# First attention: second query tile first, masks before copies; expert stage: first weights by a transfer of SyncE

**Trace summary.** The page is one execution under the profiler, slowest core; times in us unless marked ns, Lnnn a source line. Parts: engine busy times, 40 slices in busy tenths (PEclk is TensorE's granted clock), DMA queues, the critical chain, the costliest instruction groups (busy, mean ns, idle before and its releaser), DMA issues. The chain is left out here.

```text
span 2811.5 us, 72090 instructions
## 1 busy us (share of the span) xinstructions
PE 2346.5 (83%) x21404; PEld 1820.4 (65%) x21404; DVE 1896.4 (67%) x8141; ACT 1388.9 (49%) x3317; POOL 1383.5 (49%) x1580
## 2 busy tenths in 40 slices
PE   6888888778689981869999799958987999999986
PEld 4666666545366660757777577747775777777755
DVE  4666666656488873657888579965655777777746
ACT  2333333322366650546666456635554666666624
POOL 4666666400366654547787365623332554554401
PEclk9999999989799995989999899989998999999978
DMA  2000000033100001220000100000000000000001
GB/s 73 3 0 0 0 0 0 20 80 68 70 2 0 0 22 57 63 84 2 0 0 0 39 2 1 0 0 2 0 0 23 2 0 0 0 0 0 0 1 31
DMA packets 38281, 45.51 MB, mean 16 GB/s; under 512 B 6160, under 2 KB 28777, under 8 KB 37804
## 3 DMA queue, kind: packets, MB, share of 16 engines
q1 hardware_dynamic: 35820, 38.89, 4.9%
q0 software_dynamic: 2304, 4.79, 0.5%
HBM read 36.62 MB, written 9.74 MB: 16 GB/s over the span
## 5 line engine op out<-in xcount | busy, mean ns | idle before, releaser
L1102 POOL TENSOR_TENSOR a_sm<-a_sm,a_top 128x512 f32<-128x512 f32 x512 | 523.5, 1040 | 281.2 <-DVE a_top L900 279.3
L1025 ACT ACTIVATE a_pr<-a_sm 128x512 f32<-128x512 f32 x512 | 315.2, 626 | 239.1 <-POOL a_sm L1102 151.0
L900 DVE CUSTOM_DVE_ANT_0 a_sm<-bank,cst 128x256 f32<-128x256 f32 (+1 forms) x1024 | 300.9, 352 | 106.6 <-PE bank L762 104.5
L776 PE MATMUL bank<-cst,a_pr 128*128 128x128 f32 x2304 | 310.3, 277 | 0.6 <-ACT a_pt L1035 0.3
L2910 POOL TENSOR_TENSOR a_pr<-a_sm,a_rden 128x512 f32<-128x512 f32 x192 | 197.1, 1047 | 228.2 <-DVE a_rden L2696 227.8
L776 PEld LDWEIGHTS bank<-cst,a_pr 128*128 128x128 f32 x2304 | 257.6, 142 | 33.4 <-issue 22.8
L908 DVE COPY a_pt<-bank 128x512 f32<-128x512 f32 x272 | 186.5, 686 | 131.7 <-PE bank L776 131.6
L1035 ACT ACTIVATE a_pt<-bank 128x512 f32<-128x512 f32 x304 | 177.1, 588 | 87.7 <-PE bank L776 83.7
L2670 DVE CUSTOM_DVE_ANT_0 a_sm<-bank,cst 128x256 f32<-128x256 f32 (+1 forms) x512 | 149.8, 353 | 52.4 <-PE bank L2554 45.2
L796 PEld LDWEIGHTS bank<-a_pt,a_v 128*32 128x32 f32 x4608 | 119.0, 109 | 99.8 <-issue 89.0
L796 PE MATMUL bank<-a_pt,a_v 128*32 128x128 f32 x4608 | 155.7, 275 | 17.7 <-issue 6.8
(11 more groups left out here) (493 smaller groups left out, 5971.4 us busy)
## 6 DMA issues: line engine op xcount, KB each, us to landing
f_spread<-gate_rows SPq DMA_DIRECT2D x16, 512.0 KB, 7.1
W<-in_l_w SPq DMA_DIRECT2D x2, 2048.0 KB, 9.8
x_sorted<-in_l_blank SPq DMA_DIRECT2D x4, 660.0 KB, 7.5
f_xin<-x_sorted SPq DMA_DIRECT2D x10, 264.0 KB
X<-in_x SPq DMA_DIRECT2D x4, 512.0 KB, 8.4
a_bias<-bias_rows SPq DMA_DIRECT2D x1, 2048.0 KB, 7.6
X<-y_rows SPq DMA_DIRECT2D x8, 256.0 KB, 4.9
out_x<-X SPq DMA_DIRECT2D x8, 256.0 KB, 2.3
```

The costliest lines, as they stand in the source:

```text
L776: mm = pe.transpose(tbank[j % 2][:, c * P:(c + 1) * P], pr[j][:, c * P:(c + 1) * P], ident)
L900: ins = dve.tensor_tensor_reduce(sm[j][:, m * kw:(m + 1) * kw], sbank[j][:, m * kw:(m + 1) * kw], mk, 1.0, 3.0e38, ALU.add, ALU.min, top[: ...
L1025: act.activation(pr[j][:, :], sm[j][:, :], ACT.Exp, scale=-1.0).then_inc(S["probs"], 1)
L1102: pool.tensor_tensor(whole, whole, top[:, qt, a:a + m].unsqueeze(2).to_broadcast([P, m, kw]), ALU.subtract).then_inc(S["shifted"], 1)
```

**Timings so far.**

| what | value |
|---|---|
| time, median of 3 runs | 2810.99 us (2808.35 to 2811.08) |
| the profiled execution's own time | 2813.41 us |
| its span | 2811.5 us |
| busy share of the span | PE 83%, PEld 65%, DVE 67%, ACT 49%, POOL 49% |
| first attention | about 45 to 566 us of the span |
| expert tiles | first weight copy at 1127.8 us, last at 1219.4 us |
| 256 KB load of y_rows into X, issue to landing | 4.9 us (median) |

**Computes.**

```python
def _L0_attn_ref(x, W_kv, g_kv, W_kdec, W_vdec, W_q, W_qdec, W_krope, W_qrope, W_o):   # 16 heads
    kv_c = x @ W_kv
    kv_c = kv_c * jax.lax.rsqrt(jnp.mean(kv_c * kv_c, axis=-1, keepdims=True) + EPS) * g_kv
    q_c = x @ W_q
    k_content, v = heads(kv_c @ W_kdec, 8), heads(kv_c @ W_vdec, 8)
    q_content = heads(q_c @ W_qdec, 8)
    k_rope, q_rope = heads(x @ W_krope, 32), heads(q_c @ W_qrope, 32)
    q_rope, k_rope = _apply_rope(q_rope, cos, sin), _apply_rope(k_rope, cos, sin)
    q, k = jnp.concatenate([q_content, q_rope], -1), jnp.concatenate([k_content, k_rope], -1)
    scores = jnp.where(causal, jnp.einsum('bhqd,bhkd->bhqk', q, k) / jnp.sqrt(40.0), -jnp.inf)
    out = jnp.einsum('bhqk,bhkd->bhqd', jax.nn.softmax(scores, axis=-1), v)
    return merged(out) @ W_o

def _L1_ffn_ref(x, gate_w, gate_b, w1, b1, w2, b2):          # 8 experts, 2 of them for a token
    ...
    for i in range(E):
        wi = w_flat[:, i:i + 1]
        h = jax.nn.relu(jnp.einsum('nd,hd->nh', x_flat * wi, w1[i]) + b1[i])
        y = jnp.einsum('nh,dh->nd', h, w2[i]) + b2[i]
        out = jnp.where(wi > 0, y, out)
```

**Modification.** In the first attention the two quads of the second query tile go first, and the quad of the first tile last; the projection steps are made in the order q, q, k, k, q, q, k, k, so that the first quad waits for four rotary sums and the second for eight. VectorE masks all four units of a slot and takes a second step out before it copies turned unit 1. In the expert stage SyncE fetches the first weights of each tile from DRAM into one of four buffers, between the loads of the rows; GpSimd's copy is gone.

```diff
-        self.units = [(0, heads, P) for heads in early] + [(1, heads, SEQ) for heads in late]
+        early, late = [(0, heads, P) for heads in early], [(1, heads, SEQ) for heads in late]
+        self.units = late + early if late_first else early + late
...
-        self.first_late = len(early) // 4
+        self.second = len(late if late_first else early) // 4
...
+        def tile_of(e):
+            return e ^ 1 if hd.late_first else e
...
             def scores(i, s):
                 b, q = divmod(s, NQ)
+                steps.wait_q_and_k(pe, S, 2 * i + b, q)
                 if q == 0:
-                    steps.wait_q_and_k(pe, S, 2 * i + b)
...
                     mask(i, s, 1)
                     steps_in(i, s, 0)
-                copies(i, s, (0, 1))
+                if lanes == 1:
+                    copies(i, s, (0, 1))
                 if in_loop(i):
                     mask(i, s, 2)
                     steps_in(i, s, 1)
                     mask(i, s, 3)
-                    if lanes == 2:
+                if lanes == 2:
+                    copies(i, s, (0, 1))
+                    if in_loop(i):
                         steps_in(i, s, 2)
...
-        self.kinds = ["rms", "cq", "ck"] + ["q"] * 4 + ["k"] * 4 + ["v"]
+        self.kinds = ["rms", "cq", "ck"] + ["q", "q", "k", "k"] * 2 + ["v"]
...
+    def wait_q_and_k(self, pe, S, seq, q):
+        if q == 0:
+            pe.wait_ge(S["k_ready"], seq + 1 + CREDIT)
+            pe.wait_ge(S["rope_added"], 8 * seq + 4 + CREDIT)
+            pe.wait_ge(S[self.out_of(1)], self.nth_out(seq, 1) + CREDIT)
+        if q == 1:
+            pe.wait_ge(S["rope_added"], 8 * seq + 8 + CREDIT)
...
-            w1 = [sb(f"w1{i}", [P, BANK]) for i in range(3)]
+            w1 = [sb(f"w1{i}", [P, BANK]) for i in range(4)]
+            w1_in = [sem(f"w1_in{i}") for i in range(4)]
...
-                for G in range(GROUPS):
-                    if G >= 3:
-                        sp.wait_ge(summed, 4 * (G - 2) + CREDIT)
+                def load(G):
                     rows = x_sorted[G * BANK:(G + 1) * BANK, :].rearrange("(t p) d -> p t d", p=P)
                     sp.dma_start(xin[G % 3][:, :, :], rows).then_inc(loaded[G % 3], 16)
+                load(0)
+                for n in range(NT):
+                    if n >= 4:
+                        sp.wait_ge(h_mm, n - 3 + CREDIT)
+                    e = expert(sp, n)
+                    sp.dma_start(w1[n % 4][:, :], core.dram["l1_w1"][:, bass.ds(e * BANK, BANK)]).then_inc(w1_in[n % 4], 16)
+                    if n < 2:
+                        load(n + 1)
+                    elif n >= 7 and n % 4 == 3 and n // 4 + 2 < GROUPS:
+                        sp.wait_ge(summed, n - 3 + CREDIT)
+                        load(n // 4 + 2)
...
-                    for n in behind(0):
-                        if n >= 3:
-                            pool.wait_ge(h_mm, n - 2 + CREDIT)
-                        e = expert(pool, n)
-                        pool.tensor_copy(w1[n % 3][:, :], w("l1_w1")[:, bass.ds(e * BANK, BANK)]).then_inc(w1_copied, 1)
...
-                        pe.wait_ge(w1_copied, n + 1 + CREDIT)
+                        pe.wait_ge(w1_in[n % 4], 16 * (n // 4 + 1) + CREDIT)
```

More of the change, by code:

```diff
@@ L523, with __init__ @@
     H = 16
-    def __init__(self, dv, per, early, late, place, column):
+    def __init__(self, dv, per, early, late, place, column, late_first=False):
         self.dv, self.per, self.place, self.column = dv, per, place, column
@@ L528, in __init__ @@
         self.cols = self.blocks * P
-        self.units = [(0, heads, P) for heads in early] + [(1, heads, SEQ) for heads in late]
+        early, late = [(0, heads, P) for heads in early], [(1, heads, SEQ) for heads in late]
+        self.units = late + early if late_first else early + late
+        self.late_first = late_first
         self.quads = len(self.units) // 4
-        self.first_late = len(early) // 4
+        self.second = len(late if late_first else early) // 4
         self.at = {}
@@ L573 @@
     place=lambda h: (h % 4 * 32, 32, h // 4, h // 4),
-    column=lambda h: (h // 8, h % 4, h // 4 % 2))
+    column=lambda h: (h // 8, h % 4, h // 4 % 2),
+    late_first=True)
 L1_HEADS = Narrow(
@@ L677, in end_of @@
         def end_of(e):
-            return (e // 2) * NQ + (hd.first_late - 1, NQ - 1)[e % 2]
+            return (e // 2) * NQ + (hd.second - 1, NQ - 1)[e % 2]
         def all_quads(eng, slot):
@@ L786, in values @@
                     pe.wait_ge(S[steps.out_of(NS - 1)], total(i, 2 * per_lane, (s // NQ + 1) * per_lane) + CREDIT)
-                if q in (0, hd.first_late):
-                    pe.wait_ge(S["gathered"], total(i, 4, s // NQ * 2 + qt) + CREDIT)
+                if q in (0, hd.second):
+                    pe.wait_ge(S["gathered"], total(i, 4, s // NQ * 2 + (q > 0)) + CREDIT)
                 nb = kw // P
@@ L921, in residual @@
                 dve.wait_ge(S["projected"], 4 * i + e + 1 + CREDIT)
-                epilogue.dve(dve, core, B, S, i, e, x_tile(4 * i + e), YB[:, 0:DM])
+                epilogue.dve(dve, core, B, S, i, e, x_tile(4 * i + tile_of(e)), YB[:, 0:DM])
             def tile_stats(i, e):
@@ L928, in tile_stats @@
                 carry_waits(core, dve)
-                dve.bn_stats(B["stat"][:, :], x_tile(t)).then_inc(S["stats"], 1)
+                dve.bn_stats(B["stat"][:, :], x_tile(4 * i + tile_of(e))).then_inc(S["stats"], 1)
             def tile_aggregate(i, e):
@@ L935, in tile_aggregate @@
                 carry_waits(core, dve)
-                dve.bn_aggr(B["mv"][:, e % 4, :], B["stat"][:, :]).then_inc(S["aggregated"], 1)
+                dve.bn_aggr(B["mv"][:, tile_of(e) % 4, :], B["stat"][:, :]).then_inc(S["aggregated"], 1)
             def keep_moments(i, e):
@@ L1202, in alloc @@
         B["tt"] = [sb(f"tt{i}", [P, 2, SEQ]) for i in range(2)]
-    def wait_q_and_k(self, pe, S, seq):
+    def wait_q_and_k(self, pe, S, seq, q):
+        if q:
+            return
         pe.wait_ge(S["k_ready"], seq + 1 + CREDIT)
@@ L1313, in alloc, with chunk @@
         S["diagonal"] = sem("diagonal")
+    def chunk(self, j):
+        return self.kinds[:j].count(self.kinds[j])
     def copy_x(self, pool, core, B, S, b, seq):
@@ L1337, in pe @@
             return mm
-        c = self.rank(j) % 4 * P
+        c = self.chunk(j) * P
         w = F["q"][:, P + c:P + c + P] if kind == "q" else weight(core, 0, "l0_wkrope")[:, c:c + P]
@@ L1370, in pool @@
             pool.wait_ge(S[self.out_of(j)], self.nth_out(seq, j) + CREDIT)
-            r = self.rank(j)
-            tt = B["tt"][r % 2]
+            tt = B["tt"][self.rank(j) % 2]
             dst = B["q"][b] if kind == "q" else B["kx"][b]
-            pool.tensor_tensor(dst[:, r % 4, :], tt[:, 0, :], tt[:, 1, :], ALU.add).then_inc(S["rope_added"], 1)
+            pool.tensor_tensor(dst[:, self.chunk(j), :], tt[:, 0, :], tt[:, 1, :], ALU.add).then_inc(S["rope_added"], 1)
 def l1_attention(core, ctx, next_weights=()):
@@ L1819, in l1_ffn @@
             y_loaded = [sem(f"y_loaded{i}") for i in range(TILES // 4)]
-            (eps_set, gated, x_turned, x_out, w1_copied, h_mm, hidden, down, biased, summed, stats, moments, std_out, rstd_out,
+            (eps_set, gated, x_turned, x_out, h_mm, hidden, down, biased, summed, stats, moments, std_out, rstd_out,
              y_ready, turned) = [sem(s) for s in (
-                 "eps_set", "gated", "x_turned", "x_out", "w1_copied", "h_mm", "hidden", "down", "biased", "summed", "stats",
+                 "eps_set", "gated", "x_turned", "x_out", "h_mm", "hidden", "down", "biased", "summed", "stats",
                  "moments", "std_out", "rstd_out", "y_ready", "turned")]
@@ L1886, in slot @@
                         for c in range(4):
-                            mm = pe.matmul(HB[n % 2][:, c * P:(c + 1) * P], w1[n % 3][:, c * P:(c + 1) * P], xT[n % 2][:, :],
+                            mm = pe.matmul(HB[n % 2][:, c * P:(c + 1) * P], w1[n % 4][:, c * P:(c + 1) * P], xT[n % 2][:, :],
                                            start=True, stop=True)
```

**Forecast.** TensorE was taken as the first attention's busiest engine (437.78 of 521 us), with the removed waits on its path. 2811 - 48 (attention) - 6 (experts) = 2757 us, range 2735 to 2790.

**After the run.** The kernel now needs 3.0% less time.

The changed kernel takes 2726.84 us (median of 4 runs, 2724.5 to 2728.94) against 2809.98 us before: a ratio of 0.9704, 95% interval 0.9688 to 0.9721. It is 83 us faster, where 54 us were forecast (2757 us).

The account below looks back on a forecast made before the run.

Parts of the forecast that it names:

- the 48 us of the first attention: First attention: gain expected to stay after later copies hold back turns and VectorE gets fuller, about 48 us.
- 57.6 us at most: First attention: ceiling from TensorE's waits for GpSimd's last rotary sum (23.4) and VectorE's step take-outs (17.2, 17.0).
- The waits for the step: First attention: TensorE waits 32 times until VectorE takes a projection step out of its bank, 17.2 and 17.0 us.
- About 10 us: First attention: deduction because the later copy can hold back third and fourth turns and VectorE gets fuller.
- the part for the sequence boundary: First attention: TensorE's wait for GpSimd's last rotary sum at 15 sequence boundaries goes, 23.4 us together.
- The expert stage: GpSimd's 0.62 us copy goes; TensorE's 0.29 us idle per tile may close, at most 11.6 us, 6 net.
- The feared lateness of the fetches: Expert stage: weight fetches of 256 KB land late and hold each of 40 tiles by about 1 us.
- The strongest way to the other side: Late fetches add 40 us, stalled turns leave attention 25 us of gain: 2826 us; slower given 0.06.

**Why the change gained more than predicted.**

The change made the kernel 83 us faster (2809.98 to 2726.84 us); 54 us were forecast, 48 in the first attention and 6 in the expert stage. The direction and the places were right. The size of the attention's part was not.

**Main cause.** VectorE works its queue in order. In the first attention the copy of turned unit 1 stood in it at a point where TensorE had not yet turned the unit. Before one such copy in the trace VectorE idled 1.80 us, with the masks of units 2 and 3 and a projection step behind the copy; over the stage it idled 81.1 us ahead of its copies of turned units, and 5.5 us once masks and step went first. With this one order changed and nothing else the kernel took 2744.45 instead of 2810.68 us: 66 of the 83 us. It is the masks that have to fill the gap: with the masks alone moved ahead of the copy the kernel took 2761.63 against 2807.27 us, with the step alone moved ahead 2822.37 against 2810.68 us. In that last run TensorE's clock also fell from 2.4 to 1.2 GHz for 34 us of the stage, in or just behind eight of the 15 idle stretches of 2.8 to 3.0 us at its sequence boundaries. By an estimate from the same trace that may be all of its loss, and the move itself brought about nothing.

**The step that failed: the 48 us of the first attention, from "57.6 us at most" (23.4 + 17.2 + 17.0) less about 10.** The loop of the first attention, from the first to the last weight load for content scores, became 72.4 us shorter. Three parts of the term were too low and one too high. Too low were these:

- The waits of TensorE for the masks of units 2 and 3 were left out. The projection of the output and the turned reciprocals use those units' banks, and waited 5.7 and 6.2 us by the matrix rows, 9.0 and 12.2 us by the weight-load rows. With VectorE's order changed they vanished. The forecast spoke of masks that come sooner, but put no price on it.
- The waits for the step were priced by the idle time of the matrix rows, 34.2 us. The weight-load rows show 21.2 + 20.8 = 42.0 us. The end of a multiplication is modelled in the profile, so part of a wait stands in those rows as busy: with VectorE's order alone changed, the same 4454 multiplications of the loop were busy for 400.68 us instead of 414.34, at the same granted clock of 1.00, while the weight loads stayed at 315 to 316 us. In that run the idle time of the matrix rows explains 49 of the 63.4 us by which the loop shrank. The waits for step and masks in the weight-load rows, 63 us together, had forecast its length to 1 us (423 against 422.2). That is in part luck: the sum left out 7.8 us that were gained at the sequence boundary, and new waits beside them. In the runs with the step alone moved (444 forecast, 497.2 measured) and with the quads' order alone changed (462, 476.4) no sum of waits came true. The page "Trainium Kernel Development and Optimization" of the Trainium skill says under Performance Expectations that matmul busy time is a bad metric for how close a kernel is to roofline, because matmuls are pipelined, and names the busy share of the weight loads as one of two good ones. The trace agrees that busy matrix rows overstate the work: 414.34 us fell to 400.68 with nothing taken away.
- About 10 us were taken off for turns held back by the later copy and for a fuller VectorE. With VectorE's order alone changed, TensorE's matrix rows show neither, only 4.0 us more of waits without a releaser. Waits of the scores for VectorE (6.4, 2.8 and 0.9 us in the whole change) came up only where the quads' order was changed too.

**Too high was the part for the sequence boundary.** It was put at 23.4 us, the whole wait for GpSimd's last rotary sum. With the quads' order alone changed the wait vanished at all 15 boundaries, but the loop became only 9.2 us shorter, because waits for VectorE behind it grew (from 15.9 to 21.6 us for one step, and several small ones). So the errors went opposite ways and partly cancelled: VectorE's order brought 63.4 us where 34.2, less the 10, stood, and the quads' order 9 where 23.4 stood.

**The expert stage was right in mechanism and nearly in size.** Forecast were 6 us, with 11.6 as the most. With the fetch by SyncE alone put into the kernel before, it took 2804.41 against 2810.68 us, and the stage became 8.7 us shorter by the traces (8.2 in the whole change). The cause is VectorE's addition beside GpSimd's copy, which fell from 0.71 to 0.27 us, and with it TensorE's wait for VectorE ahead of its transposes, which fell from 10.4 to 3.6 us. With a useless copy of the same size put back into GpSimd's queue of the changed kernel the addition took 0.71 us again, that wait was 10.2 us, and the stage took 89.6 us, against 89.5 before the change and 81.3 after. The feared lateness of the fetches did not occur: a transfer of 256 KB landed after 3.3 us (2.9 to 4.1), and no multiplication waited for one.

**The strongest way to the other side** (late fetches, stalled turns, 2826 us) did not occur in either half. The whole adds up from its parts: VectorE's order, the quads' order and the fetch, each alone, bring 66.2 + 9.7 + 6.3 = 82.2 us, against 83.1.

**What to carry to other kernels.**

An in-order engine that idles ahead of an instruction holds back everything behind it: look there for work whose inputs are already there, and put that ahead, not work that is itself still on its way (here the masks shortened the loop by 47 us; the step alone, on which VectorE then waited 0.93 us, gained nothing). To price waits on TensorE, read the weight-load rows beside the matrix rows, since part of a wait can stand in the latter as busy, and list every wait that the cause explains, small ones too. A wait removed at one place is worth only what the next wait behind it does not take back (23.4 us of waiting gave 9). When a run comes out slower, read the granted clock of the stage before putting it all down to the order.

**What the hardware showed beyond that.**

A GpSimd copy of 128x512 from SBUF to SBUF (0.62 us) stretches a VectorE addition of 128x128 with both inputs in SBUF from 0.27 to 0.71 us, though the two touch no common buffer. The addition ended 0.15 to 0.17 us behind the copy whenever the two overlapped, whether it had started 0.06, 0.15 or 0.41 us into it (and so took 0.72, 0.62 or 0.37 us): it is held until the copy is done. The page "SBUF — State Buffer" of the Trainium skill states under Who interferes with whom that a VectorE instruction with two SBUF inputs contends with a GpSimd instruction that reads SBUF, and under Summary: rules for kernel authors that the second one to issue is fully blocked until the first finishes. The trace agrees: 0.72 us is the rest of the copy (0.56 us) and 0.16 us.
